# Last stage of a mixture-of-experts layer: the sum of a token's two rows on TensorE instead of VectorE

### What does this kernel compute?

```python
    x = x + ga * attention(h)
    h = _layernorm(x, axis=-1) * (1 + cb) + sb
    # ffn
    top_vals, top_idx = jax.lax.top_k(logits, 2)
    top_w = jax.nn.softmax(top_vals, axis=-1)
    h1 = jnp.square(jax.nn.relu(jnp.einsum('nd,edh->enh', xf, w1)))
    y = jnp.einsum('enh,ehd->end', h1, w2)
    y_sel = y[top_idx, jnp.arange(N)[:, None]]
    out = jnp.einsum('nk,nkd->nd', top_w, y_sel)
    x = x + gb * out
```

### What does the change do?

The six single PSUM banks are declared as three tensors of two banks each, and the experts use halves of them as before. In the last stage TensorE multiplies each piece by the identity, once for each of the two rows of a token, and both products accumulate in a pair of banks: four matmuls of 512 columns in float32 for a piece. VectorE reads the sum from PSUM, multiplies by the gates and adds x. A load into a used buffer now waits for TensorE, and TensorE waits for VectorE's first pass before it writes a pair of banks again.

```diff
-        xps = many(pb, "e_xps", [P, 512])
-        hps = many(pb, "e_hps", [P, HID])
-        yps = many(pb, "e_yps", [P, 512])
+        xpb, hpb, ypb = (pb(c, n, [P, 2 * 512]) for n in ("e_xps", "e_hps", "e_yps"))
+        xps, hps, yps = ([t[:, q * 512:(q + 1) * 512] for q in range(2)] for t in (xpb, hpb, ypb))
+        zps = (xpb, hpb, ypb)
...
             for n in range(2 * B):
                 if n >= NY:
-                    sp.wait_ge(summed, n - NY + 1)
+                    sp.wait_ge(pair_ps, n - NY + 1)
                 sp.dma_start(yk[n % NY][:].rearrange("p t k e -> p t (k e)"), pairs[n]).then_inc(pair_in[n % NY], 16)
...
+            for q in range(2):
+                pe.wait_ge(xT_ready[q], count_of(q, ROUNDS) + 1 + FREE)
+                pe.wait_ge(relu_done[q], count_of(q, ROUNDS) + FREE)
+                pe.wait_ge(y_ready[q], count_of(q, ROUNDS) + FREE)
+            for n in range(2 * B):
+                pe.wait_ge(pair_in[n % NY], 16 * (n // NY + 1))
+                if n >= len(zps):
+                    pe.wait_ge(pair_taken, n - len(zps) + 1)
+                for h in range(TT // 2):
+                    for k in range(2):
+                        last = pe.matmul(zps[n % len(zps)][:, h * 512:(h + 1) * 512], g["ident"][:],
+                                         yk[n % NY][:, 2 * h:2 * h + 2, k, :], start=(k == 0), stop=(k == 1))
+                last.then_inc(pair_ps, 1)
...
             for n in range(2 * B):
                 r = n % NY
-                dve.wait_ge(pair_in[r], 16 * (n // NY + 1))
-                st.done(dve.tensor_tensor(z[n % 2][:], yk[r][:, :, 0, :], yk[r][:, :, 1, :], ALU.add))
-                st.done(dve.tensor_tensor(z[n % 2][:], z[n % 2][:], gates[:, n // 2:n // 2 + 1, :].broadcast_to((P, TT, E)), ALU.mult))
+                dve.wait_ge(pair_ps, n + 1)
+                dve.tensor_tensor(z[n % 2][:], zps[n % len(zps)][:].rearrange("p (t e) -> p t e", t=TT),
+                                  gates[:, n // 2:n // 2 + 1, :].broadcast_to((P, TT, E)), ALU.mult).then_inc(pair_taken, 1)
+                dve.wait_ge(pair_taken, n + 1)
                 if n >= NY:
                     dve.wait_ge(stored[r], 16 * (n // NY))
                 dve.tensor_tensor(og[r][:], z[n % 2][:], g["x1s"][:, n], ALU.add).then_inc(summed, 1)
```

More of the change, by code:

```diff
@@ L1213, in experts @@
             sems(n) for n in ("x_turned", "xT_ready", "w1_ready", "hid_ps", "relu_done", "hT_ready", "y_ps", "y_ready", "ratio_ready", "weighed"))
-        gates_in, carried, v_step, summed = (sem(c, f"e_{n}") for n in ("gates_in", "carried", "v_step", "summed"))
+        gates_in, carried, v_step, summed, pair_ps, pair_taken = (
+            sem(c, f"e_{n}") for n in ("gates_in", "carried", "v_step", "summed", "pair_ps", "pair_taken"))
         pair_in, stored = sems("pair_in", NY), sems("stored", NY)
@@ L1353, in relu @@
                 dve.wait_ge(hT_ready[q], n + FREE)
-                dve.tensor_scalar(rl[q][:].rearrange("p c t -> p (c t)"), hps[q][:], 0.0, None, ALU.max).then_inc(relu_done[q], 1)
+                dve.tensor_scalar(rl[q][:].rearrange("p c t -> p (c t)"), hps[q], 0.0, None, ALU.max).then_inc(relu_done[q], 1)
             st = Steps(dve, v_step)
```

### What did one profiled run look like?

How to read it: one execution, slowest core, us unless ns; L and a number is a source line. 1 busy time by engine, 2 the same in 40 slices (tenths; PEclk the granted TensorE clock), 3 DMA queues, 4 the chain that set the end, 5 groups by cost and what they waited for, 6 DMA issues and landing times. The chain is left out here.

```text
span 1960.7 us, 41448 instructions
## 1 busy us (share of the span) xinstructions
PE 1726.6 (88%) x15392; PEld 738.8 (38%) x15393; DVE 1576.9 (80%) x2306; ACT 1404.0 (72%) x2685; POOL 365.9 (19%) x591
## 2 busy tenths in 40 slices
PE   7799999999999999999999999998566539999991
PEld 4342222222222222222222222222455438888880
DVE  6589999999999999999999999992888634444446
ACT  4558999999999999999999999996212114444440
POOL 7650100101101010010110101000033332222220
PEclk9899999999999999999999999999877659999995
DMA  7662231221422112122112221101744122222217
GB/s 216 190 182 64 54 52 35 45 52 38 130 45 46 45 39 51 35 45 50 40 45 44 46 45 38 31 13 56 275 159 159 55 77 65 64 63 63 65 55 260
DMA packets 106595, 153.48 MB, mean 78 GB/s; under 512 B 23344, under 2 KB 72629, under 8 KB 106425
## 3 DMA queue, kind: packets, MB, share of 16 engines
q1 hardware_dynamic: 95672, 130.12, 25.2%
q0 software_dynamic: 6528, 16.89, 2.5%
q10 hardware_dynamic: 4224, 4.19, 0.6%
HBM read 90.32 MB, written 61.08 MB: 77 GB/s over the span
## 5 line engine op out<-in xcount | busy, mean ns | idle before, releaser
L591 DVE TENSOR_REDUCE a_negmax<-a_mps 128x1 f32<-128x1024 f32 x1024 | 1174.2, 1216 | 87.5 <-PE a_mps L449 86.8
L739 ACT ACTIVATE a_p<-a_ring 128x512 f32<-128x512 f32 x2048 | 1105.3, 598 | 58.4 <-PE a_ring L471 43.4
L484 PE MATMUL a_ring<-a_p,a_v 128*32 128x256 f32 x8192 | 654.4, 391 | 18.9 <-ACT a_oT L704 18.9
L471 PE MATMUL a_ring<-a_q,a_k 51*128 51x512 bf16 x2048 | 636.1, 383 | 11.3 <-DMA a_q<-a_mparts 6.3
L449 PE MATMUL a_mps<-a_k,a_q 48*128 48x512 bf16 x2048 | 628.6, 383 | 12.4 <-DMA a_v<-v_quads 9.6
L484 PEld LDWEIGHTS a_ring<-a_p,a_v 128*32 128x32 f32 x8192 | 163.4, 108 | 426.4 <-issue 246.2
L471 PEld LDWEIGHTS a_ring<-a_q,a_k 51*128 51x128 bf16 x2048 | 127.4, 93 | 466.1 <-ACT a_p L739 397.9
L383 POOL TENSOR_TENSOR a_mparts<-a_mrow,a_unit 16x128 bf16<-16x128 f32 x64 | 28.6, 446 | 1061.8 <-ACT a_mrow L696 1061.8
L1354 DVE TENSOR_SCALAR e_relu<-e_hps 128x512 f32<-128x512 f32 x73 | 50.5, 691 | 143.6 <-PE e_hps L1286 143.6
L1286 PE MATMUL e_hps<-e_xT,e_w 128*128 128x128 f32 x1168 | 148.7, 281 | 14.4 <-issue 13.1
L1286 PEld LDWEIGHTS e_hps<-e_xT,e_w 128*128 128x128 f32 x1168 | 137.6, 193 | 37.1 <-issue 33.1
(11 more groups left out here) (191 smaller groups left out, 1219.4 us busy)
## 6 DMA issues: line engine op xcount, KB each, us to landing
o_quads<-a_oT SPq DMA_DIRECT2D x32, 512.0 KB, 2.7
a_k<-k_parts SPq DMA_DIRECT2D x384, 32.0 KB
a_q<-q_parts SPq DMA_DIRECT2D x384, 32.0 KB
m_o<-o_quads SPq DMA_DIRECT2D x6, 2048.0 KB, 11.2
e_x<-x_rows SPq DMA_DIRECT2D x76, 129.5 KB, 2.1
v_quads<-p_vaug SPq DMA_DIRECT2D x8, 1024.0 KB, 5.8
a_v<-v_quads SPq DMA_DIRECT2D x32, 256.0 KB
c_yk<-y_pairs SPq DMA_DIRECT2D x8, 1024.0 KB, 7.8
```

The costliest lines, as they stand in the source:

```text
L471: pe.matmul(eps[e % 3][:], ks[q % NBUF][rows, f // 2, u % ST * P:(u % ST + 1) * P], qs[q % NBUF][rows, u // ST, f // 2, :], start=True, st ...
L484: last = pe.matmul(ops[32 * f:32 * f + VW, cols], vs[q % NBUF][:, i, (f // 2) * VW:(f // 2 + 1) * VW], probs[u % NPROB][:, f, cols], start ...
L591: dve.tensor_reduce(negmax[m % NMAX][:, col:col + 1], mps[i % 2][:], AX.X, ALU.max, negate=True).then_inc(mtaken[i % 2], 1)
L739: act.activation(probs[w % NPROB][:, f, :], eps[e % 3][:], ACT.Exp).then_inc(edone, 1)
```

### How long did it take before?

| | us |
|---|---|
| median of three runs | 1963.13 (1959.75 to 1965.91) |
| profiled execution | 1962.49 |
| its span | 1960.7 |
| TensorE busy | 1726.6 (88%) |
| VectorE busy | 1576.9 (80%) |
| ScalarE busy | 1404.0 (72%) |
| VectorE's maximum over 128x1024 float32 in PSUM (L591), one | 1.216 |
| end of TensorE's last matmul | 1917.5 |
| first pass of the last stage begins | 1926.94 |

### What did the forecast say?

Transfers were taken to pace the last stage at about 4 us a tile, with VectorE nearly full too. A last load 1.3 us later plus 2.3 us behind it made +3.6 us, or 1966.8 us; range 1963 to 1972.

### What happened to the run time?

About level: a run takes 0.29% more time than it did.

| | before | after |
|---|---|---|
| median, us | 1963.28 (1959.75 to 1965.91, 6 runs) | 1970.22 (1963.73 to 1972.49, 6 runs) |
| ratio to before | | 1.0029 (95%: 1.0018 to 1.0040) |
| profiled execution, us | 1962.49 | 1963.73 |
| its span, us | 1960.7 | 1962.0 |

The kernel became slower by 0.29%, 5.7 us (3.5 to 7.9). The two medians alone are 6.9 us apart; the text goes by the ratio, since it is the figure that has an interval. The two profiled executions are only 1.3 us apart, because the one of the changed kernel was the fastest of its six and began its last stage 3 us earlier. So from here on the last stage is measured by itself: from the first issue of a load of pairs to the end of the span. It took 1960.7 - 1920.89 = 39.8 us before and 1962.0 - 1917.95 = 44.05 us after, 4.2 us more.

What follows compares the result with a forecast made beforehand.

Steps and rivals of the forecast that it cites:

- VectorE loses a pass of 1.2 us a piece, and the rate stays with the transfers: Last stage: VectorE loses 1.2 of 3.7 us a tile; buffers wait for TensorE, transfers keep the rate at about 4 us.
- The pass out of PSUM: Last stage, VectorE: a pass over 1024 columns of PSUM should cost the same as before, 1.22 us.
- Four matmuls of 512 columns cost 3.4 us: Last stage, TensorE: four added matmuls make a tile cost 3.4 us at full clock, 6.9 at half.
- The first piece starts at half clock and takes about 5.7 us: Start of last stage: after 9 us without work TensorE's clock is 0.50, so tile 0 takes about 5.7 us.
- the clock's return: Start of the expert stage: begun at 1615.84 us at clock 0.50, the clock was back by about 1620.2 us.
- The quicker release of later buffers gives part back, so the last load lands 1.3 us later: Last stage: fourth load leaves near 1932.6 instead of 1930.7; quicker release regains part, last load lands about 1.3 us later.
- Behind the last load stand 6.0 us of work instead of 3.7: End of last stage: 3.4 + 0.1 + 2.5 = 6.0 us behind the last load instead of 3.7, adding 2.3 us.
- The strongest rival, that the clock stays at half and the time becomes 1990 us: Last stage: TensorE waits every tile, eight tiles at 6.9 us set the pace, about 1990 us; only slower overall given, 0.30.

### Why was the prediction right, and which terms were off?

The forecast was 1966.8 us, 1963 to 1972, most likely within 0.3% and next likely slower. Measured were 1970.22 us at the median and a ratio of 1.0029 (1.0018 to 1.0040): a small loss, just within 0.3%, though the interval reaches to either side of that limit. The forecast was a sum of +3.6 us, which is at the lower end of the measured 5.7 us (3.5 to 7.9).

**The main cause.** The added work sits where the stage has nothing to hide it. The last stage, counted from the first issue of a load of pairs to the end, is three terms: the time until the fourth load may leave (the ring has three buffers), some 23 us in which the transfers set the pace, and the chain behind the last landing. The change put 1.2 us on the first (9.8 to 11.0 us after the first issue) and 2.5 us on the third (7.0 to 9.6), and the middle grew by 0.5; the stage went from 39.8 to 44.05 us, +4.2. The third term is the best shown; in the first two, slower transfers may have a share (see below, what stays open). Where parts of the work were taken away, the stage became shorter, in one profile of each kernel. With TensorE kept busy by ten extra matmuls through the first load the stage fell from 44.05 to 41.9 us, ratio 1.0017; with each piece also handed over in two halves it was 41.2 us, ratio 1.0014. With only half of TensorE's work on each piece, on top of the ten matmuls, it was 38.5 us, ratio 1.0001 (0.9993 to 1.0010). Only this last ratio lies clear of the change's 1.0018 to 1.0040; the others overlap it. Giving the eighth piece alone back to VectorE did not help (stage 44.8 us, ratio 1.0027): VectorE was still busy with the seventh, which had come the long way.

**VectorE loses a pass of 1.2 us a piece, and the rate stays with the transfers: right.** Taking the pass away with nothing in its place brought the stage only 1.7 us of eight times 1.2 (ratio 0.9989, 0.9979 to 1.0000). Pieces still came 3.9 us apart and VectorE waited 1.44 to 1.47 us ahead of each. The pass out of PSUM took 1.22 us, as forecast.

**Four matmuls of 512 columns cost 3.4 us: right.** The trace has 3.43 us a piece at a granted clock of 1.00, and 3.71 us from the first matmul to the end of the last where the engine had to wait for the piece. The Trainium skill (FP8 and Floating Point Precision, "TensorE Precision Notes") says that true float32 takes four passes through the array; 3.43 us for four matmuls of 512 columns is 1.67 ns a column, four clocks of 2.4 GHz, so the trace agrees.

**The first piece starts at half clock and takes about 5.7 us: right in kind, too long by 0.6.** It took 5.11 us. TensorE had been idle for over 9 us and began at a granted clock of 0.50, the lower level of 1.2 GHz; the clock was back 2.9 us after the first matmul, where the start of the expert stage had shown 4.5. (The prediction had put the clock's return there at 1620.2 us; a mean of 0.96 over 1620 to 1625 means 0.4 us at 0.50, so 1620.4.) In the kernel that gave the eighth piece back to VectorE, with the same first piece, it took 5.73 us, so this term moves by half a microsecond from one profile to another. The Trainium skill (TensorE: Matmul & The Clock Gate, "What's actually happening") has an idle array at 1.2 GHz and a busy one at 2.4; the trace agrees with 0.50 at the first piece and 1.00 from the second on.

**The quicker release of later buffers gives part back, so the last load lands 1.3 us later: the mechanism failed, and that the size was near was luck.** I had the fourth load leave 1.9 us later than before, and 0.6 us regained. Measured, it left 1.2 us later, and the last load landed 1.7 us later: nothing was regained, 0.5 us more were lost. The two errors had opposite signs. Before the change the way from the fourth load's leaving to the last landing was 23.0 us, with it 23.5, and in four other kernels 22.7 to 24.1 us. With the ten extra matmuls it was 23.0 us, and 22.7 when TensorE also had only half of the work on each piece; without VectorE's first pass it was the longest, and there more of the stores went ahead of the last landing (3.21 MB, 2.85 before).

**Behind the last load stand 6.0 us of work instead of 3.7: right, 0.2 short.** It was 3.7 + 2.5 = 6.2 us, because TensorE's part runs to the end of its last matmul, with no further piece behind it (3.71 and not 3.43).

**The strongest rival, that the clock stays at half and the time becomes 1990 us, did not occur.** TensorE was busy for 3.4 to 3.7 us on every piece after the first and waited at most 1.60 us between two, and the clock stayed at 1.00 to the last matmul. A fall of the clock in this stage is possible all the same: with half of the work on each piece, after a stretch with TensorE busy 1.59 of 4 us, it fell to 0.50 and the two matmuls of a piece took 3.78 us instead of 1.98. That stage was still the shortest but one of the study (38.5 us).

**What stays open.** Between 1936 and 1944 us the changed kernel's transfers moved 312 to 317 GB/s, where those of the kernel before moved 400 to 402; the missing 0.7 MB are an estimated 1.7 us at 400 GB/s. With TensorE kept busy through the first load it was 365 GB/s. No run says why, so how the 1.7 us by which the last load lands later divide between the late fourth load and slower transfers is not shown. The stage explains 4.2 us; the timed loss is 5.7 us with 3.5 to 7.9 as its interval, so no further cause is needed. But in all six kernels that have the matmuls in the last stage the timed ratio is 0.02 to 0.09% above what the stage alone would make of it, and in the one without them it is not (0.02% below). A cost of up to 1.8 us elsewhere can't be excluded. It was not tested, and one comparison's interval is wider than that.

### What carries over to other kernels?

When transfers set the rate of a pipelined stage, as here, work that moves from one engine to another counts mainly at the two ends: ahead of the first load that waits for a buffer, and behind the last one that lands. Behind the last load, work added to the chain costs its full latency (3.7 us here) and returns only what it takes from the engine behind it (1.2 us); handing the piece over in two halves brought 1.1 us of that back. Price a change of this kind by those two terms first, and measure the stage by itself, as the start of this one moved by 9 us from one profile to another (1917.1 to 1926.3), more than the whole effect.

### What did the runs show of the hardware?

- With two matmuls a piece TensorE's granted clock fell in the middle of the stage: 0.50 at 1938 to 1942 us, after 1.59 us busy of 4. With four a piece, 3.4 to 3.7 us of work every 3.9 us near the end, it stayed at 1.00. One piece's two matmuls then took as long as four had (3.78 against 3.71 us).
- The time from TensorE's first matmul until the clock came back differed: 4.5 us at the start of the expert stage, 2.9 us in the last stage.
- Loads of pairs and stores together moved 397 to 403 GB/s in the kernel before from 1937 to 1953 us, and 312 to 317 GB/s for 8 us of the changed kernel's stage.
- A float32 pass of VectorE over 1024 columns costs the same with a PSUM operand as with SBUF alone: 1224 and 1223 ns.
